# Mixture stage: where the last two output products of a token group and the bias-and-share product stand in the order of work

### What does this kernel compute?

```python
w = softmax(x @ Wr + br)                       # shares of the 8 experts
h = einsum('fd,edh->feh', x, W1) + b1
h = relu(bn(h, g1, be1, m1, v1))               # first hidden layer
h = einsum('feh,ehk->fek', h, W2) + b2
h = relu(bn(h, g2, be2, m2, v2))               # second hidden layer
y = einsum('feh,ehd->fed', h, Wo) + bo         # output product, output bias
out = x_before_norm + einsum('fed,fe->fd', y, w)
```

### What does the change do?

The ticks of the last two output products (slots 46 and 47 of 48) go from 96 and 97 to 98 and 100, which are ticks 28 and 30 of the next pass; slots 0 and 1 of the next group stay at 26 and 27. TensorE's order there was output 46, hidden 0, output 47, hidden 1 and becomes hidden 0, hidden 1, output 46, output 47. The product of shares and output biases goes from tick 31 to 34 on TensorE, its operand's copy from 29 to 30 on VectorE, the copy of the shares from 30 to 32, the addition of its result from 32 and 34 to 36 and 37, and the load of the tokens from 29 to 36. The amount of work is the same.

```diff
-        "pe": {"transpose": 15, "logits": 19, "shares": 27, "share_T": 31},
+        "pe": {"transpose": 15, "logits": 19, "shares": 27, "share_T": 34},
...
-                "norm_b": 12, "softmax": 21, "split": 22, "shares": 25, "share_T": 29, "prob": 30, "biased": 32,
-                "biased_b": 34}}
+                "norm_b": 12, "softmax": 21, "split": 22, "shares": 25, "share_T": 30, "prob": 32, "biased": 36,
+                "biased_b": 37}}
...
-    X_LOAD = 29
+    X_LOAD = 36
...
         def slot_tick(k):
 
-            return FIRST_SLOT + CHUNKS * (k if k < OVERLAP else k + OVERLAP) // SLOTS
+            place = k if k < OVERLAP else k + OVERLAP if k < SLOTS - OVERLAP else k + 2 * OVERLAP
+            return FIRST_SLOT + CHUNKS * place // SLOTS
```

### Where does the old version spend its time?

One profiled execution on the slowest core, in us unless ns is written; L12 is line 12 of the kernel. 1 busy time (PEld: TensorE's weight loads), 2 busy tenths in 40 slices (PEclk: granted clock), 3 DMA queues, 4 the chain that ended last, 5 costly groups with the idle time before them and its releaser, 6 DMA issues.

```text
span 2726.0 us, 47819 instructions
## 1 busy us (share of the span) xinstructions
PE 1879.5 (69%) x15209; PEld 1255.2 (46%) x15209; DVE 1532.1 (56%) x3842; ACT 862.2 (32%) x1975; POOL 1734.0 (64%) x1736
## 2 busy tenths in 40 slices
PE   1725454554554545453349999999999999999987
PEld 1412222222222222221127677676677677776777
DVE  6845545555554555552446665665575665656643
ACT  1411111111111111111224454454454454544555
POOL 0057777777777777773777676676676766766300
PEclk9966666766667666665559999999999999999989
DMA  2445555555555555552754444444444444444200
GB/s 73 153 117 141 140 136 139 141 137 138 140 137 140 140 136 139 141 138 77 208 152 124 127 127 121 126 128 117 125 119 127 127 117 124 126 123 124 58 10 11
DMA packets 170043, 335.32 MB, mean 123 GB/s; under 512 B 36710, under 2 KB 115001, under 8 KB 169910
## 3 DMA queue, kind: packets, MB, share of 16 engines
q0 software_dynamic: 82176, 228.89, 32.8%
q1 hardware_dynamic: 86694, 104.38, 12.6%
q10 hardware_dynamic: 1060, 0.86, 0.1%
HBM read 314.20 MB, written 20.64 MB: 123 GB/s over the span
## 4 chain that ended last, share of the span: by engine, by line
PE 37%; DVE 6%; issue 5%; ACT 3%; POOL 1%; DMA 1%; DVEq 1%; ACTq 0%; POOLq 0%
PE ps L2213 27%; PE ps L1082 7%; ACT m_h_hi L2010 2%; POOL m_gathered_rows L853 1%; DVE m_h_lo L2174 1%; ACT m_h_f L2008 1%; PE ps L2253 1%; DMA m_gathered_rows<-node_rows,m_gather_index 1%; PE ps L1061 1%; PE ps L2241 1%; DVE m_stats L2113 1%; DVE m_xr L2104 0%; PE ps L2234 0%; DVE m_xr L2188 0%; DVE m_onehot L981 0%
## 5 line engine op out<-in xcount | busy, mean ns | idle before, releaser
L853 POOL DMA_INDIRECT m_gathered_rows<-node_rows,m_gather_index x856 | 906.3, 1059 | 381.9 <-issue 245.5
L853 POOL DMA_INDIRECT gathered_rows_e<-node_rows,gather_index_e x856 | 823.9, 963 | 267.4 <-issue 235.5
L2008 ACT ACTIVATE m_h_f<-ps,m_bn_t,m_bn_s 128x512 f32<-128x512 f32 (+1 forms) x416 | 313.9, 755 | 602.2 <-PE ps L2213 602.1
L2174 DVE TENSOR_TENSOR m_h_lo<-m_h_f,m_h_hi 128x512 fp32r<-128x512 f32 (+1 forms) x416 | 275.1, 661 | 380.9 <-ACT m_h_hi L2010 380.0
L1082 PE MATMUL ps<-gathered_rows_e,onehot_e 128*32 128x260 f32 x3578 | 351.0, 546 | 81.4 <-DVE gathered_rows_e L963 81.4
L2010 ACT ACTIVATE m_h_hi<-ps,m_bn_t,m_bn_s 128x512 fp32r<-128x512 f32 (+1 forms) x416 | 311.5, 749 | 0.0
L942 DVE TENSOR_TENSOR e_sum_e<-gathered_rows_e,adm_e 128x28 f32<-128x28 f32 (+1 forms) x123 | 23.1, 188 | 455.6 <-DMA gathered_rows_e<-node_rows,gather_index_e 455.5
L1082 PE MATMUL ps<-m_gathered_rows,m_onehot 128*32 128x257 f32 x3578 | 248.3, 408 | 18.4 <-DVE m_onehot L997 18.4
L963 DVE TENSOR_TENSOR gathered_rows_e<-gathered_rows_e,ps 128x1820 f32<-128x1820 f32 (+1 forms) x123 | 249.5, 2029 | 0.3 <-ACT ps L878 0.3
L1082 PEld LDWEIGHTS ps<-gathered_rows_e,onehot_e 128*32 128x32 f32 x3578 | 139.5, 147 | 231.5 <-issue 206.0
L1061 PE MATMUL ps<-table_now_e,onehot_t_e 128*128 128x24 bf16 x1024 | 47.1, 179 | 286.2 <-DVE onehot_t_e L922 279.8
(11 more groups left out here) (234 smaller groups left out, 3078.3 us busy)
## 6 DMA issues: line engine op xcount, KB each, us to landing
place_rows_e<-edge_places SPq DMA_DIRECT2D x123, 224.0 KB
m_place_rows<-edge_places SPq DMA_DIRECT2D x123, 224.0 KB
gathered_rows_e<-node_rows,gather_index_e POOLq DMA_INDIRECT x856
m_gathered_rows<-node_rows,m_gather_index POOLq DMA_INDIRECT x856
node_rows<-acc SPq DMA_DIRECT2D x49, 132.0 KB, 1.9
node_rows<-acc SPq DMA_DIRECT2D x49, 129.0 KB
m_own<-node_rows SPq DMA_DIRECT2D x12, 516.0 KB, 4.4
inp_f<-in_x_dram SPq DMA_DIRECT2D x48, 128.0 KB, 2.1
```

The costliest lines, as they stand in the source:

```text
L853: nc.gpsimd.indirect_dma_start(ring[:, c % RING, :], None, rows_dram, bass.IndirectOffsetOnAxis(idx[:, c // HALF, c % HALF:c % HALF + 1], ...
L2008: nc.scalar.activation(h_f[:, r % 2, 0:T], product, ACT.Relu, bias=shift, scale=scale).then_inc(s_hf, 1)
L2174: nc.vector.tensor_tensor(h_lo[:, m, c, 0:T], h_f[:, r % 2, 0:T], h_hi[:, m, c, 0:T].bitcast(F32), ALU.subtract).then_inc(s_hlo, 1)
```

### How fast was the old version?

| what | before |
|---|---|
| time, median of 3 runs (lowest to highest) | 2731.61 us (2728.61 to 2734.67) |
| the profiled execution: its own time / its span | 2728.36 us / 2726.0 us |
| TensorE matmul busy over the span | 1879.5 us (69%) |
| VectorE, ScalarE, GpSimd busy | 1532.1 us (56%), 862.2 us (32%), 1734.0 us (64%) |
| mean granted TensorE clock, whole span | 0.815 |
| the mixture's products (L2213) in the chain that ended last, on TensorE | 27% of the span |

### What was predicted before the run?

TensorE was taken to set the pace, busy 100.3 of 107 us a group. 2.8 + 1.5 + 1.8, about 6.1 us at 11 changes, made 67 us, less about 5, leaving about 62: 2670 us, 8 in 10 between 2645 and 2702.

### Did it help?

Change in run time: -3.2%.

The kernel after takes 2645.27 us (median of four runs, 2638.38 to 2646.85), the kernel before 2730.82 us (four runs, 2728.61 to 2734.67): a ratio of 0.968, 95% interval 0.966 to 0.970. That is 85.6 us less, at 11 changes of group. The profiled execution after took 2646.85 us, with a span of 2644.6 us.

The account below looks back on a forecast made before the run.

Parts of the forecast that it names:

- the main cause: At each group change output 46 follows the hidden product it needs; two ready products would fill the 2.82 us stop.
- the waiting: TensorE's stops ahead of output 46 and the product of shares at a change of group: 2.8 and 1.8 us won.
- the clock: Output 46, behind its stop, takes 2.51 us instead of 1.51; with the hidden product behind it, 1.5 us lost.
- the deduction: About 5 us taken off for new, shorter waits: VectorE's additions and h_lo stand closer, GpSimd has less room.
- The slower end that was feared: Additions of outputs 46, 47 hold banks next hidden products write: 1.5 us net loss a change, 2748 us; slower 0.05.
- the part of the shares' product: The product of shares and output biases waits 1.68 us for its operand; three ticks later the operand should be there.

### Why was the prediction right in direction and too small?

**What was forecast.** TensorE sets the pace in the mixture; output 46, the last but one of a group, waits 2.8 us for the h_lo that it needs (the low part of a hidden product, made by VectorE), and the product of shares and output biases 1.7 to 1.8 us for its operand; a slow clock behind the first wait costs 1.5 us more. That made 67 us over 11 changes of group, less 5 us for new waits: 2670 us, 2645 to 2702. Measured was 2645.27 us, 85.6 us less than before and at the very edge of the range: the forecast gain of 62 us was about 24 us too small.

**Right: the main cause.** An output product that needs the hidden product just issued stood at the head of TensorE's order, while two products that were ready stood behind it; the change puts those two first. With the product of shares put back to its old place and the outputs left in their new order, the kernel took 2635.2 us instead of 2728.7, so the order of the outputs is the whole gain. The traces show the waits gone: TensorE stood 1.8 us in a group instead of 6.3.

**Right: the waiting.** 2.8 and 1.8 us were forecast, 4.6 together; TensorE's standing time fell by 4.5 us a group.

**Wrong in size: the clock.** This is the term that failed. "1.5 us lost" counted only the slow stretch behind the first wait. There was a second behind the product of shares: over 6.4 us there the granted clock was 0.73, pairs of 512-column matmuls started 0.85 us apart instead of some 0.46, and about 1.7 us were lost. The two show as busy time, which no list of waits holds. The busy time of a group fell by 3.1 us (100.4 to 97.3) with the same matmuls, 1.6 us more than the forecast had for the clock; at 11 changes that is 18 of the 24 us that were missed. That 3.1 is so close to 1.5 and 1.7 together is in part chance: two of eight groups before had further slow stretches, and five of eight after still have one. Two runs show this as cause and effect: with the first wait filled by needless matmuls and nothing reordered, the kernel got 15.2 us faster; with both filled, 36.8 us, at a granted clock of 1.00 in all nine groups cut from its trace. So of 84 us at 11 changes about 34 (11 times 3.1) were clock and about 50 (11 times 4.5) waiting.

The Trainium skill, "TensorE: Matmul & The Clock Gate", section "What's actually happening", puts it so: "the default state is throttled, and activity releases the throttle". The runs agree: 17 matmuls a group whose results nobody reads brought the clock to 1.00. In "Wait — 56ns, not 53.3ns?" the same page of the Trainium skill has back-to-back matmuls of N columns start N/1.2 GHz apart on the slow level and N/2.4 GHz plus some 2.5 ns on the fast one; for 256 columns that gives, as an estimate, 213 and 109 ns. Output 46 before took 2.51/12 = 209 ns a matmul, a usual output 1.51/12 = 126: the slow level agrees, the fast one is some 15% above the estimate, and here the measured 126 ns counts.

**Wrong: the deduction.** 5 us were taken off for new waits, of VectorE and of GpSimd's gathers. They didn't come: no line in the list of TensorE's waits grew, and GpSimd, busy 74.2 us of a group, fitted into 99.0. These 5 us and the 18 of the clock are nearly all of the miss. The slower end that was feared, additions that hold the banks of the next products, didn't come either: TensorE waited 9.1 us for additions before and after.

**Wrong: the part of the shares' product.** Its later place was credited with ending the second wait, the one for its operand. That wait came from the order of the outputs too: with both outputs between this product and the last hidden product ahead of it, its operand was copied 1.4 us early at the old place. With the outputs put back and the product left at its new place, the kernel won 25.5 us (2703.2 us), as the wait passed to the next product with half its length. On top of the reordering the move won nothing: 2645.3 us with it against 2635.2 without, each measured beside the kernel before (ratios 0.968 and 0.9657, whose intervals just overlap). The two parts don't add up: 93.5 and 25.5 us alone, 85.6 together. Both runs kept the new ticks of the copy of the shares and of the load of the tokens, and what these do by themselves was not measured.

**Not settled.** Whether the move of the shares' product costs time, and why; with intervals that overlap, its cost is not shown. With the product at its old place and the outputs reordered, one of nine groups shows a slow stretch right behind it. In the kernel after, with the product at its new place, five of eight do, as from 1935.60 to 1942.00 us:

```profile
1935.60:1942.00 6.40, 6.40 (x24) 4.74 (x20) 0.83 (x4) 1.45 (x2) 3.79 (x4) 0.73 0.82 242
```

There it follows 32 edge matmuls and 8 node products without a large product between. That this neighbourhood brings the clock down is argued from the traces and was not tried.

### What carries over to other kernels?

Where products that depend on each other go round a software pipeline, look at the seam: an order that puts two ready products between a result and its reader everywhere else may not do so where one group passes into the next. Count a stop of TensorE with the slow stretch behind it, and look for such stretches in the busy time, by start-to-start of like matmuls and by the granted clock of short windows, since the list of waits has only part of it, here 4.5 of 7.6 us a group. A second repair for the same stop should be tried without the first before it is kept.

### What did the hardware show that was not expected?

- A stop does not always bring the clock down. With the shares' product moved alone, TensorE stood 2.82 us ahead of one output product and went on at full speed (pairs 0.24 us apart); in another group it stood 2.37 us, began at full speed, and from 0.85 us on took 0.43 us a pair. The two groups have the same instructions.
- The clock fell without a stop, too. In the kernel after, it fell behind a stretch in which TensorE was busy throughout, but with edge matmuls (32 columns of weights each) and the product of shares (8 rows): 0.73 over 6.4 us in one group. In the next group the same instructions ran at 1.00, and that group took 98.3 us instead of 99.7. The kernel before shows it at another place, one of the extra slow stretches of its groups at 0.94: without a stop, behind 16 matmuls of 8 columns, edge matmuls and node products, pairs of 256-column matmuls start 0.43 us apart (1943.93 to 1944.36) instead of 0.24.

```profile
1940.48 1.85 PE L2241 MATMUL ps<-m_wr,m_columns 128*128 128x8 f32 x16
1942.26 1.08 PE L1082 MATMUL ps<-m_gathered_rows,m_onehot 128*32 128x257 f32 x16
1943.27 0.43 PE L1061 MATMUL ps<-m_table_now,m_onehot_t 128*128 128x6 bf16 x11
1943.56 0.57 PE L2213 MATMUL ps<-m_w_hi,m_h_hi 128*128 128x256 f32 x2
1943.93 0.63 PE L2213 MATMUL ps<-m_w_hi,m_h_lo 128*128 128x256 f32 x2
1944.36 0.63 PE L2213 MATMUL ps<-m_w_lo,m_h_hi 128*128 128x256 f32 x2
```

- Ten needless matmuls in a gap of 2.8 us made the kernel faster by 0.6% (15.2 us), and seven more by another 0.8%.
